# A causal convolution in a fused transformer kernel: four shifted projections, or one projection and the taps on GpSimd

## The edit

The input projection is one matmul for each half, and its result is copied to SBUF by ScalarE with the last three columns of the chunk before ahead of it. ScalarE scales the bank by the last tap into the output; GpSimd scales three shifted views by the other taps, sums them and adds the sum to that output. The projection and ScalarE's four copies for the next chunk are placed at the end of a round, the convolution ahead of the squares on GpSimd. The Silu of the first z half now precedes the two of the convolution, and the transpose of the next chunk moves behind the dt-projection. At the start, two transposes replace the sixteen and the eight scalings of the tap weights.

```diff
 # GpSimd
+            def convolve(c):
+                t = slice(CW * c, CW * (c + 1))
+                for hf in range(HALVES):
+                    pool.wait_ge(xp_done, 2 * c + hf + 1)
+                    if 2 * c + hf:
+                        pool.wait_ge(conv_done, 2 * c + hf)
+                    y = xc[:, hf, t]
+                    for k in range(CONV - 1):
+                        ins = nc.gpsimd.tensor_scalar(taps[k], xp[:, hf, 1 + k:1 + k + CW], conv_w[:, hf, k:k + 1], None,
+                                                      ALU.mult)
+                    tap(ins)
+                    tap(nc.gpsimd.tensor_tensor(taps[0], taps[0], taps[1], ALU.add))
+                    tap(nc.gpsimd.tensor_tensor(taps[0], taps[0], taps[2], ALU.add))
+                    pool.wait_ge(last_tap, 2 * c + hf + 1)
+                    ins = nc.gpsimd.tensor_tensor(y, y, taps[0], ALU.add)
+                    ins.then_inc(conv_done, 1)
+                pool.wait_ge(conv_done, 2 * (c + 1))
+                nc.gpsimd.tensor_copy(xp[:, :, 1:4], xp[:, :, 1 + CW:4 + CW]).then_inc(x_kept, 1)
             for k in range(ROUNDS):
+                if in_round(k, 2):
+                    convolve(k - 2)
                 if in_round(k, 0):
...
 # TensorE
             def in_projection(c):
                 pe.wait_ge(xT_done[2], c + 1)
-                t0 = 4 + CW * c - (CONV - 1)
                 for hf in range(HALVES):
                     if c:
                         pe.wait_ge(sp_a_done, 2 * (c - 1) + hf + 1)
-                    for k in range(CONV):
-                        ins = mm(bank[4 + hf], tapT[:, k, P * hf:P * (hf + 1)], xT[:, t0 + k:t0 + k + CW],
-                                 start=(k == 0), stop=(k == CONV - 1))
-                    ins.then_inc(pre_ps, 1)
+                    mm(bank[4 + hf], xpT[:, hf, :], xTc[c], start=True, stop=True).then_inc(pre_ps, 1)
...
+                if k == 2:
+                    mamba_transpose(0)
+                    in_projection(0)
                 if in_round(k, 1):
                     down(k - 1)
-                if k == 2:
-                    mamba_transpose(0)
                 if in_round(k, 2):
-                    in_projection(k - 2)
                     z_projection(k - 2, 0)
                 if in_round(k, 3):
                     spread_bmax(k - 3)
                 if in_round(k, 2):
                     x_projection(k - 2)
                     z_projection(k - 2, 1)
+                    dt_projection(k - 2)
                     if in_round(k, 1):
                         mamba_transpose(k - 1)
-                    dt_projection(k - 2)
+                        in_projection(k - 1)
...
 # ScalarE
+            def take_x_path(c):
+                if c:
+                    act.wait_ge(x_kept, c)
+                for hf in range(HALVES):
+                    act.wait_ge(pre_ps, 4 * c + hf + 1)
+                    f(xp[:, hf, 4:], bank[4 + hf], ACT.Copy).then_inc(xp_done, 1)
+                for hf in range(HALVES):
+                    f(xc[:, hf, CW * c:CW * (c + 1)], bank[4 + hf], ACT.Copy,
+                      scale=conv_w[:, hf, CONV - 1:]).then_inc(last_tap, 1)
...
                 if k == 2:
                     take_xT(2, 0, mamba_bank(0))
+                    take_x_path(0)
...
-                    for hf in range(HALVES):
-                        act.wait_ge(pre_ps, 4 * c + hf + 1)
-                        f(xc[:, hf, t], bank[4 + hf], ACT.Silu, bias=conv_b[:, hf:hf + 1]).then_inc(silu_done, 1)
                     act.wait_ge(pre_ps, 4 * c + 3)
                     f(sz[:, 0, t], bank[6], ACT.Silu).then_inc(silu_done, 1)
+                    for hf in range(HALVES):
+                        act.wait_ge(conv_done, 2 * c + hf + 1)
+                        f(xc[:, hf, t], xc[:, hf, t], ACT.Silu, bias=conv_b[:, hf:hf + 1]).then_inc(silu_done, 1)
...
                         f(sp_b[:, hf, :], sp_a[:, hf, :], ACT.Exp).then_inc(sp_exp, 1)
+                    if in_round(k, 1):
+                        take_x_path(k - 1)
                     for hf in range(HALVES):
                         act.wait_ge(sp_exp, 2 * c + hf + 1)
                         f(sp_a[:, hf, :], sp_b[:, hf, :], ACT.Ln, bias=1.0).then_inc(sp_ln, 1)
```

More of the change, by code:

```diff
@@ L95, in build @@
         maxT = sb("maxT", [12, 2, CW], BF16)
-        oT = sb("oT", [P, 2, CW])
+        xp = sb("xp", [P, 2, 4 + CW])
+        oT = xp[:, :, 4:]
         resid = oT
@@ L167, in build @@
         q1 = probs[0:RANK, 1, 2, D:2 * D]
-        w_tap = probs[:, 2, 0:2, :].rearrange("p a t -> p (a t)").rearrange("p (k h e) -> p k h e", k=CONV, h=HALVES)
-        tapT = sb("tapT", [P, CONV, DI])
+        xpT = sb("xpT", [P, HALVES, P])
         zT = sb("zT", [P, DI])
@@ L185, in build @@
         diag = ring[:, 4, :].rearrange("p (i t) -> p i t", i=TPC)
+        taps = [ring[:, 11 + k, :] for k in range(CONV - 1)]
         bnd_a, bnd_b, bnd_h = ring[:, 5:7, :], ring[:, 7:9, :], ring[:, 9:11, :]
@@ L257, in build @@
         fc_ps, relu_done, relu2_done, pj_ps = sem("fc_ps"), sem("relu_done"), sem("relu2_done"), sem("pj_ps")
+        xp_done, last_tap, tap_step = sem("xp_done"), sem("last_tap"), sem("tap_step")
+        conv_done, x_kept = sem("conv_done"), sem("x_kept")
         pre_ps, silu_done = sem("pre_ps"), sem("silu_done")
@@ L540, in _, with tap @@
                                                 pattern=[[0, 2], [1, P]], channel_multiplier=-1).then_inc(masked, 1)
+            tapped = [0]
+            def tap(ins):
+                ins.then_inc(tap_step, 1)
+                tapped[0] += 1
+                pool.wait_ge(tap_step, tapped[0])
+            def convolve(c):
[16 more added lines that the diff above has]
+                nc.gpsimd.tensor_copy(xp[:, :, 1:4], xp[:, :, 1 + CW:4 + CW]).then_inc(x_kept, 1)
+            pool.wait_ge(weights_in, 16 * N_WEIGHTS)
             for k in range(ROUNDS):
+                if in_round(k, 2):
+                    convolve(k - 2)
                 if in_round(k, 0):
@@ L672, in _ @@
             qkv(2)
[L673 to L677, removed]
-                    for hf in range(HALVES):
-                        o = 2 * P * k + P * hf
-                        ins = tr(b[:, o:o + P], w_tap[:, 2 * g + k, hf, :], ident[:, :])
-                ins.then_inc(prep_pe, 1)
+            for hf in range(HALVES):
+                tr(slot(4 + hf)[:, 0:P], w_in[:, hf, :], ident[:, :]).then_inc(prep_pe, 1)
             qkv(3)
@@ L897, in x_projection @@
             def x_projection(c):
-                pe.wait_ge(silu_done, 4 * c + 2)
+                pe.wait_ge(silu_done, 4 * c + 3)
                 pe.wait_ge(xT_done[1], min(c + 4, CHUNKS))
@@ L911, in dt_projection @@
                        stop=True).then_inc(dt_ps, 1)
-                pe.wait_ge(silu_done, 4 * c + 3)
+                pe.wait_ge(silu_done, 4 * c + 1)
                 for i in range(TPC):
@@ L1196, in _ @@
             middle_parts(1)
-            for g in range(2):
-                act.wait_ge(prep_pe, 5 + g)
-                took(f(tapT[:, 2 * g:2 * g + 2, :].rearrange("p k d -> p (k d)"), prep_bank(4 + g), ACT.Copy))
+            for hf in range(HALVES):
+                act.wait_ge(prep_pe, 5 + hf)
+                took(f(xpT[:, hf, :], prep_bank(4 + hf)[:, 0:P], ACT.Copy))
             take_qkv(3)
@@ L1449, in _ @@
             dve.wait_ge(weights_in, 16 * N_WEIGHTS)
[L1450 to L1453, removed]
+            v.memset(xp[:, :, 0:4], 0.0).then_inc(prep_dve, 1)
             low_parts(1)
```

## The program it belongs to

```python
xz = jnp.einsum('bld,ed->ble', x, W_in)              # W_in: 512 x 128
x_path, z_path = jnp.split(xz, 2, axis=-1)           # 256 features each
xc = jax.lax.conv_general_dilated(x_path^T, conv_w, window_strides=(1,), padding=[(3, 0)],
                                  feature_group_count=256)   # depthwise, 4 taps, causal
xc = _silu(xc^T + conv_b)
x_dbl = jnp.einsum('bld,ed->ble', xc, W_x)           # dt_low (64), B (16), C (16)
dt = jnp.einsum('blr,dr->bld', dt_low, W_dt) + b_dt
delta = jnp.minimum(softplus(dt) + 0.0001, 10.0)
...                                                  # scan over the tokens, then y * _silu(z_path)
```

## The kernel as it stood

| what | value |
|---|---|
| median time | 897.77 us (895.92 to 900.79) |
| profiled execution | 898.26 us, span 896.5 us |
| busy, share of the span: TensorE | 79% |
| VectorE | 79% |
| ScalarE | 59% |
| GpSimd | 38% |
| the four-tap projection: line 881, matmul records | 64, 28.3 us busy, 531 to 596 us |
| stretch 530 to 610 us: busy PE, DVE, ACT, POOL | 71.6, 46.4, 45.9, 6.3 us |

### Profiler output for the unedited kernel

How to read it: one execution, slowest core, us unless ns; L and a number is a source line. 1 busy time by engine, 2 the same in 40 slices (tenths; PEclk the granted TensorE clock), 3 DMA queues, 4 the chain that set the end, 5 groups by cost and what they waited for, 6 DMA issues and landing times.

```text
span 896.5 us, 16023 instructions
## 1 busy us (share of the span) xinstructions
PE 705.6 (79%) x5912; PEld 270.8 (30%) x5912; DVE 712.4 (79%) x1017; ACT 524.6 (59%) x1194; POOL 345.1 (38%) x342
## 2 busy tenths in 40 slices
PE   1767788898999899999998999883666675667664
PEld 0443333333323323322232455531111221221212
DVE  7778877898799999899964264749999989989981
ACT  2522546776777777888888746553333553553543
POOL 9200221111111013010110332001899999999981
PEclk9965879998999999999998999996776977786775
DMA  4352113100100000000000000000000000000000
GB/s 117 80 89 46 52 27 81 25 2 3 37 2 2 2 1 3 1 2 2 2 3 1 1 1 27 27 30 24 0 1 0 1 5 8 1 12 1 1 13 12
DMA packets 20885, 16.71 MB, mean 19 GB/s; under 512 B 3984, under 2 KB 19525, under 8 KB 20805
## 3 DMA queue, kind: packets, MB, share of 16 engines
q1 hardware_dynamic: 20804, 15.67, 8.0%
HBM read 11.01 MB, written 4.46 MB: 17 GB/s over the span
## 4 chain that ended last, share of the span: by engine, by line
PE 37%; DVE 32%; POOL 10%; issue 10%; ACT 6%; DMA 2%; SPq 2%; DVEq 0%; ACTq 0%; POOLq 0%
DVE maxcol L1498 18%; PE bank L781 11%; PE bank L763 6%; POOL arena_v L582 4%; PE bank L744 4%; DVE arena_v L1726 4%; POOL arena_v L554 4%; PE bank L935 3%; ACT probs L1249 2%; DVE xn L1391 2%; DVE arena_v L1587 2%; PE bank L881 2%; DMA arena_k<-split_parts 1%; PE bank L750 1%; ACT bank L1331 1%
## 5 line engine op out<-in xcount | busy, mean ns | idle before, releaser
L1498 DVE TENSOR_REDUCE maxcol<-bank 128x2 f32<-128x1024 f32 (+3 forms) x320 | 323.2, 1060 | 52.8 <-PE bank L750 28.2
L1249 ACT ACTIVATE probs<-bank 128x512 f32<-128x512 f32 (+3 forms) x640 | 300.3, 536 | 89.3 <-PE bank L763 83.1
L539 POOL TENSOR_SCALAR_AFFINE_SELECT probs<-probs 128x256 f32<-128x256 f32 x128 | 52.0, 406 | 413.9 <-ACT probs L1249 413.8
L781 PE MATMUL bank<-probs,arena_v 128*32 128x256 f32 (+3 forms) x2560 | 192.0, 380 | 0.5 <-POOL probs L539 0.5
L935 PE MATMUL bank<-arena_k,sel 32*128 32x512 f32 x512 | 100.3, 839 | 86.2 <-DVE arena_v L1587 81.6
L1726 DVE TENSOR_TENSOR_SCAN arena_v<-bank,carry,arena_v 128x512 f32<-128x512 f32 x128 | 156.9, 1267 | 11.6 <-POOL arena_v L554 10.9
L1331 ACT ACTIVATE bank<-bank,neg_ag 128x512 f32<-128x512 f32 x128 | 79.2, 657 | 128.5 <-PE bank L935 128.5
L582 POOL TENSOR_TENSOR arena_v<-arena_v,c_rep 128x1024 f32<-128x1024 f32 x63 | 148.0, 2350 | 9.1 <-DVE arena_v L1726 4.9
L763 PE MATMUL bank<-arena_q,arena_k 51*128 51x512 bf16 (+3 forms) x640 | 132.9, 368 | 8.8 <-ACT probs L1249 7.2
L744 PE MATMUL bank<-arena_k,arena_q 48*128 48x512 bf16 (+3 forms) x640 | 124.8, 374 | 16.9 <-DVE maxcol L1498 13.3
L554 POOL TENSOR_SCALAR arena_v<-arena_v 128x1024 f32<-128x1024 f32 x64 | 66.9, 1045 | 54.9 <-DVE arena_v L1587 49.7
(11 more groups left out here) (225 smaller groups left out, 686.1 us busy)
## 6 DMA issues: line engine op xcount, KB each, us to landing
split_parts<-parts SPq DMA_DIRECT2D x8, 384.0 KB, 3.5
arena_q<-split_parts SPq DMA_DIRECT2D x48, 64.0 KB
arena_k<-split_parts SPq DMA_DIRECT2D x48, 64.0 KB
x<-in_L_attn_x SPq DMA_DIRECT2D x4, 256.0 KB, 3.1
arena_q<-maxT SPq DMA_DIRECT2D x64, 3.0 KB
parts<-bc_rows SPq DMA_DIRECT2D x4, 256.0 KB
c_rep<-bc_rows SPq DMA_DIRECT2D x4, 256.0 KB
out_x<-x SPq DMA_DIRECT2D x4, 256.0 KB, 2.3
```

The lines of the kernel that those rows point to most:

```text
L781: ins = mm(pv_ps[32 * n:32 * n + 32, lo:hi], vaug[:, j, 4 * quad + n, :], probs[:, s % 3, n, lo:hi], start=(j == 0 and part == 0), stop=(j ...
L1249: f(probs[:, s_ % 3, n, q0:CW], st_bank[(4 * s_ + n) % 3][:, q0:CW], ACT.Exp, scale=DK ** -0.5).then_inc(exp_done, 1)
L1498: v.tensor_reduce(maxcol[:, w_ % 2, i, 2 * m:2 * m + 2, g], job_banks("piece", gp)[:, :, 0:w], AX.X, ALU.max).then_inc(scores_max, 1)
```

## On the chip

Run time went up by 5.0%.

The changed kernel takes 942.57 us (940.07 to 948.04), 1.050 times the kernel before (95% interval 1.046 to 1.054). Its profiled execution has a span of 938.3 us against 896.5.

What follows compares the result with a forecast made beforehand. Rounds 2 to 5 were taken as a ring through all engines, with TensorE busy but not ending every wait. Terms of +5 and +4.7 (round 2), +1.2 (rounds 3, 4) and +3 us (round 5) gave +14: 912 us, range 902 to 921.

Steps and rivals of the forecast that it cites:

- the direction: Whole kernel: slower, chance 0.82; within 0.5% 0.10; faster 0.08.
- The price of a scaling: GpSimd's convolution: a scaling half taken as half of a 1.22 us row, three of them within 5.3 us for a half.
- The sums: GpSimd's convolution: each sum taken to cost 1.14 us, like a product of 128x512.
- In rounds 3 and 4 the convolution hides: Rounds 3 and 4: GpSimd's convolution adds no time; only the z Silu going first costs +1.2 us for both.
- +3 us: Round 5: the convolution, started after the Exp near 590, ends past 599.03, where the Silu began, about +3 us.
- +4.7 us: Round 2: transpose copy and table load after the dt-projection, four copies between Exp and Ln, about +4.7 us.
- A projection of a quarter gains little: After round 2, TensorE's shorter input projection gains little; only the first four-tap projection, 7.14 us, stood bare on the chain.
- the other way that the prediction named: If TensorE holds round 3 and the convolution hides from there, some 5 us of projection go: 893 us; faster 0.08.
- The forecast for the start: Kernel start: the four-tap weights no longer prepared there lie off the chain; no gain was counted.

## Review

### Why the prediction was wrong

The kernel was forecast to become slower, 912 us (902 to 921), by 14 us. It took 942.57 us: the direction held, the size missed by a factor of three. In what follows rounds 2 to 5 are those that project the Mamba layer's four chunks, and "the stretch" is the time from VectorE's first normalised Mamba chunk to its read of the scan's flag, which covers these rounds. It was 95.0 us before and 139.5 us after, by one trace of each kernel.

**The main cause.** GpSimd's convolution, 17.5 to 18.3 us for each chunk of 512 tokens, stands on a ring through TensorE, ScalarE and GpSimd that is run four times: dt-projection, the next transpose and its copy, table load, Exp, copy of the projection, convolution, Silu, x-projection. With the convolution alone left out, the stretch fell from 139.5 to 115.5 us: 24 of the 44.5 us added, of which 5.1 in round 2, 0.5 in round 3, 7.4 in round 4 and 11.3 in round 5. With every scaling given a second operation (half of them as multiplications, half as clamps) and all else kept, it fell to 122.1 us: 17 of the 44.5 us come from the price of one form of instruction.

**The price of a scaling: the term that was mis-sized most.** The prediction took half of a clamp of 1024 elements by two constants, 0.61 us, for a multiplication of 512 by a column. It took 1.56 us. The number of operations decides: with a second operation added ("plus 0.0") the same multiplication took 0.69 us, a clamp of 512 elements 0.61 us, while a constant in place of the column (1.51 us) or an unshifted view (4.64 to 4.67 us for three) changed little. The sums were priced better, 1.14 against 1.26 us. So a half cost 8.85 us from start to start in round 2, not 5.3. The trace of the kernel before had a warning: GpSimd's own product of 128 elements with a column (line 559) took 599 and 925 ns, as long for a quarter of the elements as the estimate gave for the whole. That row, the same instruction with one operation, was the nearest, not the clamp with two. The Trainium skill, GPSIMD Engine Reference, section "Engine selection", calls one-input operations there roughly line-rate. The measured 1.56 us against 0.61 to 0.69 us for the same 512 elements does not agree with that for the form with one operation.

**"In rounds 3 and 4 the convolution hides": it did not, because of its price.** The step counted on norms that end later than the convolution. The Silu waited 0.46 us for GpSimd in round 3, so there it nearly held, but 5.92 us in round 4, and 9.95 us in round 5, where +3 us had been forecast. With the scalings at 0.61 to 0.69 us, close to the forecast 0.61, the Silus of rounds 3 and 4 did not wait for GpSimd at all and that of round 5 waited 2.71 us. The overlap was thus judged soundly for the price assumed. But even then the stretch was 27.1 us longer than before, where the forecast had +14: the other 13 us were missed in other terms, of which the order and the clock, told next, are the ones found.

**The order was priced only in ScalarE's queue, and once.** The prediction charged +4.7 us, in round 2, for the copy, the table load and the four copies ahead of Ln; its own terms (0.59, 1.28 and four times 0.6) add up to 4.3. It left out that TensorE too works in a fixed order: the next transpose and projection now stand ahead of the MLP's up- and down-projection, whose norms ScalarE does before the Silus. TensorE's new order alone, put into the kernel before with its four-tap projection, lengthened the stretch from 95.0 to 121.1 us; from the dt-projection to the down-projection it became 14.1 us in place of 6.8. This is also why round 3 became 30.5 us in place of 22.2 though its Silu hardly waited for GpSimd: without the convolution it still took 29.9. With the short projection and no convolution, putting the order back on TensorE and ScalarE together took 9.5 us off (115.5 to 105.9); the two engines' shares in that were not separated.

**"A projection of a quarter gains little": right, and the kernel with it was even slower.** In the kernel before, the x-projection of round 3 began at 561.12 us, 0.86 us after the Silu had ended, so TensorE held that x-projection back by no more than this; the other way that the prediction named, 5 us of gain there, did not come. With the single projection, ScalarE's copies, the old order and no convolution at all, the stretch was 105.9 us, 10.9 more than with 7 us of matmuls for each chunk. TensorE then idles 4.5 to 10.4 us before the x-projection, and the granted clock is 0.50 in it, 1.2 GHz: 3.7 us in place of 1.9, with the z projection behind it at 1.8 to 1.9 us in three rounds in place of 1.0. By these rows, where one of four x-projections had run slowly before, about 8 of the 10.9 us are the clock; the other 3 fit ScalarE's copies, bare for 2.1 us in the last round, and the z Silu in front. That split is an estimate from rows and had no run of its own.

That the clock has such a price is shown by a run: six more matmuls for each chunk, thrown away, brought the x-projections of the changed kernel back to a granted clock of 1.00 and 1.96 us, and took 7.7 us off its stretch. The prediction had no term for the clock. The Trainium skill, TensorE: Matmul & The Clock Gate, section "What's actually happening", says that the throttled state is the default and that activity releases it; these rows agree. It is the idle time ahead of the x-projection that goes with the low clock, and not the short projection as such: with all four taps kept and only TensorE's order changed, three of four x-projections took 3.73 us too, behind 5.8 to 6.7 us of idle time.

**The parts together.** Of +44.5 us, 24.1 go with the convolution, 9.5 with the order, 10.9 stay with the short projection and the copies. The parts depend on the sequence in which they are taken away: the order costs 26 us with the long projection (TensorE's order alone) and 9.5 with the short one. By whole times, against runs of the kernel before taken beside each (906.36 and 902.19 us), 13.8 us stay without the convolution in place of 20.4, and 8.5 with the order put back too in place of 10.9; no trace shows where this difference lies. The forecast for the start, that the weights no longer prepared lie off the chain, stays open: the first normalised chunk came between 524.7 and 532.6 us in all these kernels, which hides a gain of a few us.

### What to carry to other kernels

Price an instruction by a row of the same operation with the same number of operands and operations; where only a relative is at hand, take a wide bound. Moving work off a busy engine pays only if that engine ends the waits: here TensorE was over 80% busy in seven of the eight stretches of 10 us from 530 to 610 us, yet with the input projection cut to a quarter the rounds became longer, since the new work was serial on the ring and TensorE, left idle ahead of the x-projection, ran that at half the clock. When something is moved ahead, look at what it is now in front of, on each in-order queue.

### What was not expected of the hardware

- A GpSimd tensor_scalar with one operation took 1.48 to 1.56 us for 128x512 f32 at its fastest, and with two operations 0.61 to 0.69 us.
- VectorE's scaling of four 128x128 tiles, 1.12 us before, took 3.17 us where it fell into GpSimd's sums, as the timeline of the kernel after shows:

```profile
574.43 3.17 DVE L1428 TENSOR_SCALAR attn<-x,moments,rstd 128x128 f32<-128x128 f32 x4 [0.68 <-ACT rstd L1101]
```

  The Trainium skill, SBUF — State Buffer, section "Who interferes with whom", says that the two share a port pair which one of them holds for a whole instruction; 3.17 against 1.12 us agrees. No step of the changed kernel's chain shown above goes back to it. With the second operation added to the scalings it did reach the chain: in round 4 the two clamps and two products of VectorE ahead of the norms took 2.92 and 2.68 us beside GpSimd's sums, and 0.87 and 1.20 us with the convolution left out.
